# A graph network on one core: the second edge convolution gathers half of its rows by matmul, with its sums split 3 by 9 and some work moved to GpSimd

## The chip, the cores and the metric

The kernel runs on one core of one Trainium2 chip. The metric is the device time of one execution in microseconds (us). Engines are named as in the profile: PE is TensorE's matmul, PEld its weight load, DVE is VectorE, ACT is ScalarE, POOL is GpSimd and SP is the sync engine, which here only issues DMAs. Each engine runs its own list of instructions in order, and they wait for one another on semaphores.

## The reference, cut to what matters

A graph of 3125 nodes and 100000 edges, each node with 16 features. Four layers run one after the other, each followed by a residual sum and a layer norm: a mean of edge features, two edge convolutions (one layer), a third convolution with weights from two edge features, and two rounds of a normalised graph convolution. The edges come sorted by `dst`; `src` is random. The change touches the second edge convolution:

```python
w = _edge_weights(edge_attr, fc1_w1, fc1_b1, fc1_w2, fc1_b2)     # relu(edge_attr @ w1 + b1) @ w2 + b2
wa = w[:, :NS * NS].reshape(E, NS, NS)                            # NS = 16
wb = w[:, NS * NS:].reshape(E, NV, NS)                            # NV = 4
s = s0[dst]
v = v0[dst]
path_a = jnp.einsum('ei,eij->ej', s, wa)
path_b = jnp.einsum('eic,ec,eij->ej', v, sh1, wb) * float(1.0 / np.sqrt(3.0))
msg = (path_a + path_b) * float(1.0 / np.sqrt(NS + NV))
node1 = _seg_mean(msg, src, N)                                    # mean of the edges' messages at each source node
```

## The kernel before

Nodes lie in 25 blocks of 128 (`NB`), edges in 98 steps (`NSUP`) of 8 tiles (`T`) of 128 edges. Both edge convolutions run the same code, with `l` (or `p`) 0 and 1; all per-step buffers are double, chosen by `b = s % 2`, and the loops go over pairs of steps. One step `s` of the second convolution is this.

- SP loads the edge features (`load_eat`) and the node numbers (`load_idx`).
- POOL gathers the rows `s0, v0` of all 8 tiles from a table in DRAM by 8 indirect DMAs, in two halves (`gather_half`, L485), each half when `p_done` says that the buffer has been read two steps ago.
- PE makes the hidden layer of the next step (`hidden`, L802), whose relu is ACT's (L579), then the weights `w` of two tiles at a time (`weights`, L812), and between them the scatter of earlier steps (`scatter_tile`, L796).
- DVE multiplies the gathered vectors with the edge directions and sums over the three coordinates (L1243, L1246), multiplies `w` in PSUM with the rows (`products_of`, L1184, four per step), sums over the inputs (`reduce_half`, L1192, two), and splits each message in a high part that the fp32r matmul takes whole and a low part (`split_half` L1210, `low_half` L1215). `spread_half` (L1224, two per step) multiplies these parts with a one-hot row that says to which of 5 groups of nodes the source belongs (`oh_h`, L1257).
- ACT builds the other half of the source's address, one-hot rows over 640 nodes, as relu(1 - |i - node|): `source_onehots`, L586 and L589, for tiles 0 to 6; DVE makes tile 7 (L1261).
- PE adds the messages to the nodes: `scatter_tile` multiplies the one-hot of a tile, 5 chunks of 128 columns, with the spread parts, 5 x 32 columns, into two PSUM banks. The second half of a step's tiles is scattered two steps later, the first half one step later.

So the order within each engine's list is written out by hand, by the functions named `step` of PE, ACT and DVE. Elsewhere the kernel has the pattern that the change brings in: the mean at the start (L1069, L1074, L763) and the last two rounds (L1479, L675, L681, L919, L935, `window_onehots`) walk, for each step or pair, over the blocks that its sorted `dst` touch: `load_window` reads the first block, the end and a running count from a table in SBUF into registers, a hardware loop runs over the blocks, and for each block one-hot rows are made and matmuls done. The table for single steps (`window_table`, L1029 to L1039) is made after the first convolution.

Of the kernel before, what the change touches and what calls it, by code (L numbers as in the profile page):

```python
# [36 lines left out]
AT = 7  # L37
# [22 lines left out]
assert N > (NB - 1) * P  # L60
assert PAIRS % 2 == 1 and NSUP % 2 == 0 and NSUP % R == 2 and EP >= E and NP_ > N
# [10 lines left out]
def build(nc, a):  # L72
    with ExitStack() as ctx:
# [35 lines left out]
        src_n = sb("src_n", [P, NSUP, T])  # L109
        rhat = sb("rhat", [P, NSUP, T, 3])  # L110
# [28 lines left out]
        oh_h = sb("oh_h", [P, 2, T, NH])  # L139
        oh_e = sb("oh_e", [P, 2, TE, NH])  # L140
# [65 lines left out]
        s_srct = sem("s_srct")  # L206
        s_hfill = sem("s_hfill")
# [22 lines left out]
        s_row = sem("s_row")  # L230
        s_rowv = sem("s_rowv")
# [19 lines left out]
        idx_in = [[sem(f"idx_in{p}_{b}") for b in range(2 if p < 3 else R)] for p in range(5)]  # L251
        gl_in = [[[sem(f"gl_in{p}_{b}_{h}") for h in range(2)] for b in range(2)] for p in range(2)]
# [10 lines left out]
        eat_in = [[sem(f"eat_in{l}_{b}") for b in range(2)] for l in range(2)]  # L263
# [20 lines left out]
        vtab = nc.dram_tensor("vtab", (NSUP, SUP), F16, kind="Internal").ap()  # L284
        vpair = vtab.rearrange("(j b) n -> j (b n)", b=2)
# [24 lines left out]
        def _(sp):  # L310
# [6 lines left out]
            sp.dma_start(row_i, a["src_row"]).then_inc(s_row, 16)  # L317
            for l in range(2):
# [21 lines left out]
            def load_eat(l, b, s):  # L340
                sp.dma_start(eat[0:2 * EK, b, 0:SUP // 2], a["eat"][bass.ds(s, 1), :, :].rearrange("o k n -> k (o n)")).then_inc(eat_in[l][b], 16)

            for p in range(2):
# [8 lines left out]
                store_table(p)  # L352
                if p == 1:
                    sp.wait_ge(s_rowv, 1)
                    sp.dma_start(vtab, row_v).then_inc(s_vtab, 16)
                with sp.Fori(1, PAIRS) as i:
                    for b in range(2):
                        sp.wait_ge(h_mm[p], i * 2 + (b - 1))
                        load_eat(p, b, i * 2 + b)
                        for h in range(2):  # L360
                            sp.wait_ge(gl_in[p][b][h], i * 16 * (T // 2))
                        load_idx(p, b, i * 2 + b)

# [12 lines left out]
            for k in range(2):  # L376
                load_vb(k, k)
                for h in range(2):
                    sp.wait_ge(gl_in[1][k][h], PAIRS * 16 * (T // 2))
                load_idx(2, k, 2 * k)  # L380
# [46 lines left out]
        def _(pool):  # L427
# [3 lines left out]
            nc.gpsimd.memset(ht[:, :, :], 1.0).then_inc(s_hfill, 1)  # L431
# [46 lines left out]

            def gather_half(p, b, seen, h):
                pool.sem_inc(s_step, 1)  # L480
                if h == 0:
                    pool.wait_ge(idx_in[p][b], seen * 16)
# [6 lines left out]
            for p in range(2):  # L489
                pool.wait_ge(s_tab, 16 * (p + 1))  # L490
                for b in range(2):
                    for h in range(2):
                        gather_half(p, b, 1, h)
                with pool.Fori(1, PAIRS) as i:
                    for b in range(2):
                        for h in range(2):
                            pool.wait_ge(p_done[p], i * 8 + (4 * b + 2 * h - 6))
                            gather_half(p, b, i + 1, h)
# [23 lines left out]
        def _(act):  # L522
# [53 lines left out]
            for l in range(2):  # L576
# [5 lines left out]
                def source_onehots(s, b, h):  # L582

                    t0, t1 = 4 * h, min(4 * h + 4, AT)
                    for t in range(t0, t1):
                        nc.scalar.activation(oh5[:, b, t, :], iota_f[:, 0:CW], ACT.Abs,  # L586
                                             bias=src_n[:, bass.ds(s, 1), t]).then_inc(a_abs[l], 1)
                    act.wait_ge(a_abs[l], s * AT + t1)
                    nc.scalar.activation(oh5[:, b, t0:t1, :], oh5[:, b, t0:t1, :].bitcast(F32),  # L589
                                         ACT.Relu, bias=ones[:, 0:1], scale=-1.0).then_inc(a_done[l], 1)  # L590

                def step(s, b, first, last):
# [3 lines left out]
                    if not last:  # L596
                        if not (first and b == 0):
                            act.wait_ge(w_mm[l], s * 4)
                        hidden(s + 1, 1 - b)
                    if not first:  # L600
                        act.wait_ge(sc_mm[l], s * T)
                    source_onehots(s, b, 1)

                if l == 0:
# [1026 lines left out]
```

## Time and profile before

| | us |
|---|---|
| median of three runs | 3978.28 (3973.54 to 3979.9) |
| the profiled execution | 3965.43 |
| its span | 3963.6 |
| PE busy | 3424.5 (86%) |
| DVE busy | 3300.3 (83%) |
| ACT busy | 2902.2 (73%) |
| POOL busy | 2802.3 (71%) |
| mean granted TensorE clock | 0.941 |

The span is the time from the first to the last instruction. Busy time leaves out registers, branches, semaphores and the issue of DMAs, so a POOL that issues indirect DMAs without a break shows as about 76% busy. The second edge convolution runs from about 1337 to 2385 us, a quarter of the span.

### The profile page before, as it was taken

Reading aid. Unit: us, or ns where it says so; the run is one execution under the profiler, and the core shown is the slowest. Engines: PE = TensorE matmul, PEld = TensorE weight load, DVE = VectorE, ACT = ScalarE, POOL = GpSimd, SP = SyncE. Lnnn points to the kernel's source line nnn. Section 1 sums busy time; section 2 is a strip of 40 time slices with the busy share of each in tenths; the row PEclk is TensorE's granted clock in tenths of the full one; section 3 lists DMA queues with packets and bytes.
Section 4 is the critical chain, followed back from the end, with each engine's and each line's share of the span. In section 5 each row is a group of like instructions: output and inputs, shape, how many; then the busy total and the mean of one; then the engine's idle time right before and its main releaser. Section 6 shows DMA issues by size and latency. Waiting matters only on the chain.

```text
span 3963.6 us, 106770 instructions
## 1 busy us (share of the span) xinstructions
PE 3424.5 (86%) x29290; PEld 2897.8 (73%) x29291; DVE 3300.3 (83%) x6445; ACT 2902.2 (73%) x3881; POOL 2802.3 (71%) x2743
## 2 busy tenths in 40 slices
PE   3569999999999699999999996888886888878887
PEld 3448888888888577777777776788885777757776
DVE  6789999999999688888888887888876788768886
ACT  2159999999999599999999994555432567746666
POOL 6557777777777477777777765777654777657774
PEclk9989999999999799999999997887777999989998
DMA  6011111111111321111111111111101222222221
GB/s 82 28 19 24 24 24 24 24 24 24 24 24 24 22 31 29 31 29 31 30 31 31 30 31 25 36 33 33 32 19 26 44 44 44 39 35 43 43 44 29
DMA packets 284087, 125.42 MB, mean 32 GB/s; under 512 B 178942, under 2 KB 258770, under 8 KB 284054
## 3 DMA queue, kind: packets, MB, share of 16 engines
q1 hardware_dynamic: 186838, 89.52, 9.7%
q0 software_dynamic: 83104, 29.07, 8.5%
q10 hardware_dynamic: 14112, 6.43, 0.7%
q8 instruction: 16, 0.26, 0.0%
q14 instruction: 17, 0.14, 0.0%
HBM read 123.01 MB, written 1.78 MB: 31 GB/s over the span
## 4 chain that ended last, share of the span: by engine, by line
PE 34%; POOL 24%; issue 22%; DVE 10%; DMA 3%; DVEq 3%; ACT 3%; ACTq 1%; POOLq 0%; SPq 0%
POOL gb L485 17%; PE ps L796 10%; PE ps L812 10%; POOL gb L475 7%; PE ps L919 4%; PE ps L867 2%; PE ps L802 2%; PE ps L710 2%; PE ps L935 1%; ACT rest L675 1%; DVE rest L1074 1%; DMA eat<-vtab 1%; DMA gb<-table,idx 1%; DVE xt L1184 1%; ACT rest L681 1%
## 5 line engine op out<-in xcount | busy, mean ns | idle before, releaser
L485 POOL DMA_INDIRECT gb<-table,idx x1568 | 1616.8, 1031 | 553.4 <-issue 450.0
L475 POOL DMA_INDIRECT gb<-table,idx x1029 | 1070.4, 1040 | 495.0 <-issue 443.9
L796 PE MATMUL ps<-big,oh 128*128 128x290 f32 (+1 forms) x7840 | 1266.6, 309 | 1.7 <-DVE big L1224 1.7
L796 PEld LDWEIGHTS ps<-big,oh 128*128 128x128 f32 x7840 | 1073.0, 191 | 124.5 <-DVE big L1224 2.2
L812 PE MATMUL ps<-w,ht 128*128 128x320 f32 x3136 | 1007.5, 444 | 106.1 <-DVE xt L1184 104.1
L586 ACT ACTIVATE oh<-iota_f,src_n 128x640 fp32r<-128x640 f32 x1372 | 1024.7, 815 | 0.0
L589 ACT ACTIVATE oh<-oh,ones 128x2560 fp32r<-128x2560 f32 (+1 forms) x392 | 849.5, 2167 | 12.8
L812 PEld LDWEIGHTS ps<-w,ht 128*128 128x128 f32 x3136 | 556.5, 191 | 366.8 <-DVE xt L1184 174.5
L1184 DVE TENSOR_TENSOR xt<-ps,gb 128x640 f32<-128x640 f32 x784 | 642.4, 820 | 77.6 <-PE ps L812 25.9
L1192 DVE TENSOR_REDUCE msg<-xt 128x80 f32<-128x1280 f32 (+1 forms) x392 | 580.4, 1481 | 0.0
L919 PE MATMUL ps<-tabb,oht 128*128 128x240 bf16 x4410 | 515.1, 276 | 47.4 <-DVE mk L1468 29.7
L675 ACT ACTIVATE rest<-rest,dst_f x1220 | 383.0, 389 | 167.1 <-issue 165.1
L919 PEld LDWEIGHTS ps<-tabb,oht 128*128 128x128 bf16 x4410 | 432.0, 102 | 98.0 <-DVE mk L1468 34.8
L1224 DVE TENSOR_TENSOR big<-parts,oh_h 128x1160 fp32r<-128x1160 f32 (+1 forms) x392 | 426.2, 1087 | 0.2
L1453 DVE TENSOR_SCALAR oht<-eat,pid_c 128x640 bf16<-128x640 f16 (+1 forms) x980 | 314.5, 385 | 102.6 <-DMA eat<-vtab 95.3
L681 ACT ACTIVATE rest<-rest,ones x244 | 202.1, 828 | 185.5 <-DVE rest L1479 168.4
L1468 DVE TENSOR_TENSOR mk<-ps,oh_h 128x480 bf16<-128x480 f32 (+1 forms) x490 | 272.6, 595 | 62.9 <-PE ps L919 60.6
L867 PE MATMUL ps<-tabb,oht 128*128 128x80 bf16 x6615 | 301.3, 220 | 25.5 <-ACT oht L630 14.7
L867 PEld LDWEIGHTS ps<-tabb,oht 128*128 128x128 bf16 x6615 | 295.8, 112 | 27.7 <-issue 15.6
L579 ACT ACTIVATE ht<-ps,b 113x512 f32<-113x512 f32 x196 | 134.5, 686 | 157.2 <-PE ps L802 157.2
L710 PE MATMUL ps<-v,oh 128*128 128x96 f32 x1168 | 184.7, 322 | 72.2 <-DVE oh L1058 49.5
L710 PEld LDWEIGHTS ps<-v,oh 128*128 128x128 f32 x1168 | 176.5, 239 | 79.8 <-issue 79.6
(228 smaller groups left out, 2899.9 us busy)
## 6 DMA issues: line engine op xcount, KB each, us to landing
gb<-table,idx POOLq DMA_INDIRECT x2597, 2.4
eat<-in_eat SPq DMA_DIRECT2D x196, 192.0 KB, 2.4
eat<-vtab SPq DMA_DIRECT2D x98, 160.0 KB
eat<-vtab SPq DMA_DIRECT2D x49, 288.0 KB
eat<-vtab SPq DMA_DIRECT2D x98, 128.0 KB
rest<-in_edge_attr ACTq DMA_DIRECT2D x98, 64.0 KB, 1.9
idx<-in_src SPq DMA_DIRECT2D x245, 4.0 KB
idx<-in_dst SPq DMA_DIRECT2D x196, 4.0 KB, 1.5
```

Source lines behind the costliest of these rows:

```text
L475: nc.gpsimd.indirect_dma_start(out=(gb if p == 2 else gr)[:, b, t, 0:tabw[p]], out_offset=None, in_=tabs[p], in_offset=bass.IndirectOffset ...
L485: nc.gpsimd.indirect_dma_start(out=gb[:, b, t, 0:tabw[p]], out_offset=None, in_=tabs[p], in_offset=bass.IndirectOffsetOnAxis(ap=idx[:, b, ...
L586: nc.scalar.activation(oh5[:, b, t, :], iota_f[:, 0:CW], ACT.Abs, bias=src_n[:, bass.ds(s, 1), t]).then_inc(a_abs[l], 1)
L589: nc.scalar.activation(oh5[:, b, t0:t1, :], oh5[:, b, t0:t1, :].bitcast(F32), ACT.Relu, bias=ones[:, 0:1], scale=-1.0).then_inc(a_done[l], 1)
L710: mm = nc.tensor.matmul(out, oh_r[:, h, t, :], rhs_of(h, t), start=False, stop=False, skip_group_check=True)
L796: mm = nc.tensor.matmul(out, oh5[:, b, t, c * P:(c + 1) * P], big[:, b, t, 0:W], start=False, stop=False, skip_group_check=True)
L812: mm = nc.tensor.matmul(ps[:, WPAIR[l][t // 2 % 2] + c, 0:MJ * D], ht[:, b, (t // 2) * P:(t // 2 + 1) * P], w2[l][:, c, :], start=True, st ...
L867: mm = nc.tensor.matmul(ps[:, bank, u * AW:(u + 1) * AW], oht[:, k, c, e:e + P], tabk[:, c, part, :, :], start=(c + part == 0), stop=(c == ...
L919: mm = nc.tensor.matmul(ps[:, 5 + g, (t % 2) * GW:(t % 2 + 1) * GW], oht[:, b, c, t * P:(t + 1) * P], tabc[:, c, :, :], start=(c == 0), st ...
L1184: V.tensor_tensor(pv, wv, repeat(xin, 2, J_), ALU.mult).then_inc(p_done[l], 1)
L1192: V.tensor_reduce(msg[:, b, 4 * h:4 * h + 4, 0:J_], pv, AX.X, ALU.add).then_inc(r_done[l], 1)
L1224: V.tensor_tensor(big[:, b, 4 * h:4 * h + 4, 0:NH * MP[l]].rearrange("p t (h f) -> p t h f", h=NH), repeat(parts[l][:, b, 4 * h:4 * h + 4, ...
```

## The change

In the second convolution only tiles 0 to 3 are still gathered by POOL (4 indirect DMAs a step, in two quarters). The rows of tiles 4 to 7 come from PE: DVE makes, for each node block that the step touches, a one-hot of 128 nodes by 512 edges (`window_onehots`), PE multiplies it with the block's rows in three bf16 parts (`window_rows`, 12 matmuls of 28 columns for a block) into PSUM bank 4, and ACT copies them beside the gathered ones (`copy_rows`). The `dst` numbers come as a broadcast row (`load_drow`), one DMA of 128 KB a step. The source address is split 3 by 9 instead of 5 by 5: one-hots over 384 nodes for all 8 tiles by ACT, 3 chunks of 288 or 256 columns in the scatter, and spread parts of 9 x 32 columns. The vector products and the low parts go from DVE to POOL, where `turn` writes out the order. DVE prepares the new tables once, between the convolutions.

```diff
+NCL = [NC, 3]
+NHL = [NH, 9]
+AT = [7, T]
+G1 = [9, 8, 8]
+WT = T // 2
+WR = 4
...
+            def load_drow(b, s):
+                sp.dma_start(dr[:, b, :], dtab[bass.ds(s, 1), :].broadcast_to([P, WT * P])).then_inc(dr_in[b], 16)
...
+                        if p == 1:
+                            sp.wait_ge(p_done[1], i * 8 + (4 * b - 7))
+                            load_drow(b, i * 2 + b)
...
+            def gather_quarter(b, seen, h):
...
+                for t in (2 * h, 2 * h + 1):
+                    nc.gpsimd.indirect_dma_start(
...
+            def low_half(s, b, h):
+                pool.wait_ge(m_hi[1], s * 2 + h + 1)
+                nc.gpsimd.tensor_tensor(parts[1][:, b, 4 * h:4 * h + 4, D:2 * D], msg[:, b, 4 * h:4 * h + 4, 0:D],
...
+            def vectors(s, b, n):
+                pool.wait_ge(gl_in[1][b][0], n * 16 * (T // 2))
+                pool.wait_ge(gc_done, s + 2)
...
+                nc.gpsimd.tensor_tensor(vprod[:, :, :, :], gb[:, b, :, 0:12].rearrange("p t (j c) -> p t j c", c=3),
+                                        repeat(rh, 2, NV), ALU.mult).then_inc(q_done[1], 1)
...
+                nc.gpsimd.tensor_tensor(dots, vprod[:, :, :, 0], vprod[:, :, :, 1], ALU.add).then_inc(q_done[1], 1)
...
+                nc.gpsimd.tensor_tensor(dots, dots, vprod[:, :, :, 2], ALU.add).then_inc(q_done[1], 1)
...
+            def turn(s, b, n, first, more):
+                if not (first and b == 0):
+                    low_half(s - 1, 1 - b, 1)
+                if more or b == 0:
+                    vectors(s + 1, 1 - b, n + b)
+                if more:
+                    pool.wait_ge(p_done[1], s * 4 + 2)
+                    gather_quarter(b, n + 1, 0)
+                low_half(s, b, 0)
+                if more:
+                    gather_quarter(b, n + 1, 1)
...
                         hidden(s + 1, 1 - b)
+                        if l == 1:
+                            copy_rows(s + 1, 1 - b, first and b == 0)
...
+                def copy_rows(s, b, first):
+                    act.wait_ge(ge_done, s + 1)
...
+                    nc.scalar.activation(gb[:, b, T - WT:T, 0:MF],
...
+                                         ACT.Copy).then_inc(gc_done, 1)
...
+                def window_rows(s, b):
+                    pe.wait_ge(gc_done, s + 1)
...
+                    with pe.Fori(lo, hi) as c:
...
+                        pe.wait_ge(og_ready, off + c + 1)
+                        for t in range(WT):
...
+                            for part in range(3):
+                                mm = nc.tensor.matmul(ps[:, 4, 32 * t:32 * t + MF], oh,
...
+                        mm.then_inc(og_used, 1)
+                    nc.tensor.matmul(ps[:, 4, 480:512], zeros[:, 0:P], zeros[:, 0:32], start=False, stop=False,
+                                     skip_group_check=True).then_inc(ge_done, 1)
...
+                        if l == 1 and g == 1 and not last:
+                            window_rows(s + 1, 1 - b)
                         if g == 2 and not last:
                             pe.wait_ge(h_act[l], s + 1)
                             hidden(s + 1, 1 - b, n + b)
...
+                def window_onehots(s, b, n):
+                    dve.wait_ge(dr_in[b], n * 16)
+                    lo, hi, off = load_window(dve, s)
+                    with dve.Fori(lo, hi) as c:
...
+                        V.tensor_scalar(ohg[:, bass.ds(turn, 1), :].rearrange("p o n -> p (o n)"), dr[:, b, :],
+                                        node_g[:, bass.ds(c, 1)], None, ALU.is_equal).then_inc(og_ready, 1)
...
+                    else:
+                        dve.wait_ge(q_done[1], s * 3 + 3)
                     products_of(s, b, 0, first)
                     if prior:
                         split_half(s - 1, 1 - b, 1, first)
                         spread_half(s - 1, 1 - b, 0, first)
+                    if l == 1 and not last:
+                        window_onehots(s + 1, 1 - b, n + b)
                     products_of(s, b, 1, first)
```

## Rows read from the trace of the kernel before

**Rows 1.** Busy time of each engine (instructions), granted clock, DMA share, GB/s, in one stretch.
```profile
1900.00:1910.00 10.00, 9.48 (x59) 7.67 (x58) 8.54 (x17) 9.71 (x10) 7.83 (x8) 1.00 0.17 32
```

**Rows 2.** Groups by line and shape, 1600 to 2350: busy, mean ns, idle before.
```profile
L485 POOL DMA_INDIRECT gb<-table,idx x578 | 575.4, 995 | 176.1 <-issue 176.1
```

**Rows 3.** Timeline: first products of the first and last step.
```profile
1353.61 1.55 DVE L1184 TENSOR_TENSOR xt<-ps,gb 128x640 f32<-128x640 f32 x2
...
2371.22 0.82 DVE L1184 TENSOR_TENSOR xt<-ps,gb 128x640 f32<-128x640 f32 x1 [0.23 <-DVE gb L1246]
```

**Rows 4.** Groups by line and shape, 0 to 400: the wide spread of convolution one.
```profile
L1224 DVE TENSOR_TENSOR big<-parts,oh_h 128x1160 fp32r<-128x1160 f32 x27 | 36.7, 1358 | 0.0
```

**Rows 5.** Timeline of block loops: mean stage (L1069, L763), last rounds (L1479, L1453, PE).
```profile
201.21 0.23 DVE L1069 TENSOR_SCALAR rest<-dst_f,rest 128x16 f16 x1 [0.44 <-DVE rest L1074]
...
203.75 0.23 DVE L1069 TENSOR_SCALAR rest<-dst_f,rest 128x16 f16 x1 [0.98 <-DVE rest L1074]
...
206.86 1.09 PEld L763 LDWEIGHTS ps<-rest 128*128 128x128 bf16 x16 [0.91 <-issue]
...
3306.82 1.54 DVE L1453 TENSOR_SCALAR oht<-eat,pid_c 128x512 bf16<-128x512 f16 x5 [1.23 <-DMA eat<-vtab]
...
3309.72 0.52 PEld L935 LDWEIGHTS ps<-mk,rest 128*128 x12
...
3310.30 0.56 DVE L1479 TENSOR_TENSOR rest<-dst_f,rest  x1 [0.28 <-issue]
3310.45 0.10 PEld L925 LDWEIGHTS ps<-zeros 128*128 128x128 bf16 x1 [0.21 <-issue]
```

**Rows 6.** Timeline of a step at full clock: PE, and ACT's relu.
```profile
1904.07 1.34 PE L812 MATMUL ps<-w,ht 128*128 128x320 f32 x4 [0.52 <-DVE xt L1184]
...
1905.01 1.48 PE L796 MATMUL ps<-big,oh 128*128 128x160 f32 x10
...
1906.33 1.06 PE L802 MATMUL ps<-eat,w 128*128 128x512 f32 x2
...
1907.43 0.69 ACT L579 ACTIVATE ht<-ps,b 113x512 f32<-113x512 f32 x1 [0.26 <-PE ps L802]
```

**Rows 7.** Timeline in convolution one: weight loads of the scatter with 290 columns.
```profile
1005.45 1.53 PEld L796 LDWEIGHTS ps<-big,oh 128*128 128x128 f32 x10
```

**Rows 8.** Timeline: small tensor operations of POOL, and a copy of ACT.
```profile
133.00 0.50 POOL L453 TENSOR_TENSOR xt<-rhat  x1
...
134.40 0.56 POOL L457 TENSOR_TENSOR rn<-rn,xt  x1 [0.18 <-POOL rn L455]
...
100.33 0.43 ACT L550 ACTIVATE rest<-rest 128x256 bf16<-128x256 f32 x1
```

**Rows 9.** Timeline: one subtraction of POOL beside a running DVE and without.
```profile
101.61 1.11 POOL L445 TENSOR_TENSOR rest<-rest 128x256 bf16<-128x256 f32 x1
...
105.42 0.65 POOL L445 TENSOR_TENSOR rest<-rest 128x256 bf16<-128x256 f32 x1
```

**Rows 10.** Timeline of PE after two long idle times near the convolution's start.
```profile
1366.34 1.70 PE L812 MATMUL ps<-w,ht 128*128 128x320 f32 x4 [2.71 <-DVE xt L1184]
...
1381.98 2.50 PE L812 MATMUL ps<-w,ht 128*128 128x320 f32 x4 [4.13 <-DVE xt L1184]
1383.81 2.72 PE L796 MATMUL ps<-big,oh 128*128 128x160 f32 x10
1386.33 1.73 PE L802 MATMUL ps<-eat,w 128*128 128x512 f32 x2
```

**Rows 11.** The same columns as rows 1, in stretches after those idle times.
```profile
1368.00:1370.00 2.00, 2.00 (x12) 2.00 (x11) 1.95 (x3) 0.84 (x1) 1.39 (x3) 0.50 0.86 11
1370.00:1372.00 2.00, 2.00 (x8) 1.11 (x7) 1.30 (x4) 0.59 (x2) 1.57 (x2) 0.85 0.84 11
...
1386.00:1388.00 2.00, 2.00 (x6) 1.18 (x6) 1.06 (x2) 0.00 (x0) 1.57 (x2) 0.58 0.28 12
```

More of the change, by code:

```diff
@@ L36 @@
 CW = NC * P
-AT = 7
+NCL = [NC, 3]
+NHL = [NH, 9]
+AT = [7, T]
+SBANK = [[0, 1, 2, 3, 4], [0, 1]]
+G1 = [9, 8, 8]
+SUM1 = [(0, 0), (1, 0), (1, 8 * 2 * D)]
+LD = [2, 1]
+HALVES = [2, 1]
+WT = T // 2
+WR = 4
 WPAIR = [[6, 6], [2, 6]]
@@ L230, in build @@
         s_row = sem("s_row")
+        s_thirds = sem("s_thirds")
+        s_drowv = sem("s_drowv")
+        dr_in = [sem(f"dr_in{b}") for b in range(2)]
+        og_ready = sem("og_ready")
+        og_used = sem("og_used")
+        ge_done = sem("ge_done")
+        gc_done = sem("gc_done")
         s_rowv = sem("s_rowv")
@@ L262, in build @@
         sc_done = {p: sem(f"sc_done{p}") for p in (3, 4)}
-        eat_in = [[sem(f"eat_in{l}_{b}") for b in range(2)] for l in range(2)]
+        eat_in = [sem(f"eat_in{b}") for b in range(2)]
         h_mm = [sem(f"h_mm{l}") for l in range(2)]
@@ L352, in _ @@
                 store_table(p)
+                if p == 0:
+                    sp.wait_ge(s_drowv, 1)
+                    sp.dma_start(dtab, drow_v).then_inc(s_vtab, 16)
                 if p == 1:
+                    sp.wait_ge(s_vtab, 16)
+                    sp.wait_ge(s_accd, 2)
+                    for b in range(2):
+                        load_drow(b, b)
                     sp.wait_ge(s_rowv, 1)
@@ L377, in _ @@
                 load_vb(k, k)
-                for h in range(2):
-                    sp.wait_ge(gl_in[1][k][h], PAIRS * 16 * (T // 2))
+                sp.wait_ge(gl_in[1][k][0], PAIRS * 16 * (T // 2))
                 load_idx(2, k, 2 * k)
@@ L491, in _ @@
+            pool.wait_ge(s_tab, 16)
+            for b in range(2):
+                for h in range(2):
+                    gather_half(0, b, 1, h)
+            with pool.Fori(1, PAIRS) as i:
                 for b in range(2):
                     for h in range(2):
[L493 to L498, printed above, removed]
+                        pool.wait_ge(p_done[0], i * 8 + (4 * b + 2 * h - 6))
+                        gather_half(0, b, i + 1, h)
@@ L499, in gather_pair @@
+            for b in range(2):
+                for h in range(2):
+                    gather_quarter(b, 1, h)
+            vectors(0, 0, 1)
+            for b in range(2):
+                turn(b, b, 1, True, True)
+            with pool.Fori(1, PAIRS - 1) as i:
+                for b in range(2):
+                    turn(i * 2 + b, b, i + 1, False, True)
+            for b in range(2):
+                turn(NSUP - 2 + b, b, PAIRS, False, False)
+            low_half(NSUP - 1, 1, 1)
             def gather_pair(i, k):
@@ L598, in step @@
                             act.wait_ge(w_mm[l], s * 4)
+                        if l == 1 and first and b == 0:
+                            copy_rows(0, 0, True)
                         hidden(s + 1, 1 - b)
+                        if l == 1:
+                            copy_rows(s + 1, 1 - b, first and b == 0)
                     if not first:
@@ L777, in _ @@
             for l in range(2):
-                W = NH * MP[l]
+                W = NHL[l] * MP[l]
                 if l == 0:
                     pe.wait_ge(s_node, 1)
-                for bk in range(5 if l == 0 else 2):
+                for bk in SBANK[l] if l == 0 else SBANK[l] + [4]:
                     zero_bank(bk)
@@ L825, in step @@
                                 scatter_tile(s - 1, 1 - b, t - 4)
+                        if l == 1 and g == 1 and first and b == 0:
+                            window_rows(0, 0)
+                        if l == 1 and g == 1 and not last:
+                            window_rows(s + 1, 1 - b)
                         if g == 2 and not last:
@@ L1248, in step @@
+                if l == 1:
+                    dve.sem_inc(og_ready, BIAS)
+                    window_onehots(0, 0, 1)
+                def step(s, b, n, first, last=False):
+                    prior = not (first and b == 0)
+                    if l == 0:
+                        dve.wait_ge(gl_in[p][b][0], n * 16 * (T // 2))
+                    else:
+                        dve.wait_ge(q_done[1], s * 3 + 3)
                     products_of(s, b, 0, first)
@@ L1281, in _ @@
                     step(b, b, 1, True)
-                with dve.Fori(1, PAIRS) as i:
+                with dve.Fori(1, PAIRS - l) as i:
                     for b in range(2):
                         step(i * 2 + b, b, i + 1, False)
+                if l == 1:
+                    for b in range(2):
+                        step(NSUP - 2 + b, b, PAIRS, False, b == 1)
                 split_half(NSUP - 1, 1, 1, False)
                 spread_half(NSUP - 1, 1, 0, False)
-                low_half(NSUP - 1, 1, 1)
+                if l == 0:
+                    low_half(NSUP - 1, 1, 1)
                 spread_half(NSUP - 1, 1, 1, False)
```

182 lines of the change are left out of this document (118 added, 64 removed).

## The prediction, made before the changed kernel was run

> **What bounds the kernel now.** I read the page's busy line first, then the busy times inside the second edge convolution, then its groups by line, and last the timeline of single steps. The whole-span shares hide what matters: inside the convolution four engines are nearly full at once, ACT 9.71 of 10 us, PE 9.48, DVE 8.54, at a granted clock of 1.00 [rows 1]. What ends last is POOL. Its indirect gathers take 0.995 us, and before each stands 0.30 us that the view puts down to issue and to no other engine: (575.4 + 176.1) / 578 = 1.30 us each, 8 a step, 10.4 us [rows 2]. The first products of the first and the last step are 1017.6 us apart [rows 3], so 97 steps took **10.49 us** each. To gain, a step must become shorter than that.
>
> **The change: what each engine then has to do in a step.** POOL: 4 gathers x 1.30 = 5.2 us, three vector operations, 1.96 us from the start of the first to the end of the last where POOL already runs such a row (133.00 to 134.96 [rows 8]), and two low parts of some 0.5 us: 8.2 us, 2.2 less. ACT falls too: its one-hots cover 8 x 384 instead of 7 x 640 columns, about a third less of work that nearly fills it [rows 1], and it gains a copy of 112 columns (0.33 us; 256 take 0.43 [rows 8]). PE: the scatter goes from 40 matmuls of 160 columns, 1.32 us per ten (1905.01 to 1906.33 [rows 6]), to 24 of at most 288, 0.154 each by the 290-column row [rows 7]: 5.3 to 3.7 us; 12 small ones are added for each block. DVE loses its vectors, low parts and the one-hot of tile 7, but each spread grows from 640 to 1152 columns, 1.36 us [rows 4], and it gains the block loop: 0.31 us for a one-hot of 512 (1.54 / 5 [rows 5]) and the loop's own time. With starts 0.08 us closer than the durations, its list is 4 products x 0.74, 2 spreads x 1.28, 2 reductions x 1.40, 0.4 of small ones and some 1.3 for the loop: 10.0 us. Read engine by engine, nothing exceeds 10.0 us and the change would gain a little. That isn't how I forecast it, since each list also contains a wait on another.
>
> **The loop through four engines.** Follow one step. DVE's one-hots for step s+1 stand in step s, behind the spread of step s-1. PE's `window_rows` for s+1 waits for them, with the weights of tiles 4 to 7, two scatters and `hidden` queued behind it. ACT's `copy_rows` stands behind the relu of that `hidden`. POOL's vectors of s+1 wait for the copy, and behind them stand a quarter of gathers and the low part of step s. DVE's next spread waits for that low part, and its next one-hots stand behind that spread. So the circle closes once a step, and its length is a floor for the step. Its terms:
> - Spread of 1152 columns: 1.36 [rows 4].
> - Loop entry and one-hot. Entry with the register load has cost 0.98 us of idle DVE in the mean stage, and 0.28 in the last rounds where the load came earlier [rows 5]; part of it can run while the spread does. Between 0 and 0.98; I take 0.45, near the second row, as the spread is long. With the one-hot 0.31: 0.76.
> - PE: 0.1 to start, 12 small matmuls, between 0.043 each (12 in 0.52) and 0.068 (16 in 1.09); I take 0.7; the loop's exit and the closing zero matmul 0.21 + 0.10 [rows 5]: 1.11.
> - Weights, two scatters, `hidden`, until the relu starts: 3.36 now (1904.07 to 1907.43 [rows 6]); ten scatter matmuls (1.32) become six (0.92): 2.96.
> - ACT: relu 0.69 [rows 6] and copy 0.33: 1.02. The copy lies between 0.2 (half of the 256-column row) and that row's 0.43.
> - POOL: vectors 1.96 and 0.07 to start, two gathers 2.60, low part 0.5 and 0.05 to DVE: 5.18.
>
> Sum 12.39. 24 crossings of block borders in 98 steps add a second block to a quarter of the steps, with 0.44 of loop time [rows 5] and 0.31 each: 0.19. **12.6 us**, against 10.49. Between the ends of the unknown terms (11.3 with the loop entry hidden, fast matmuls and a low part of 0.3; 14.7 with all of them slow) it stays above. DVE, 10.0, then waits over 2 us a step, and the removed POOL and DVE work lies beside that wait and is worth nothing. What could break the circle, POOL's first quarter of gathers (2.60) ahead of the vectors, is not done.
>
> **What the clock adds.** In such a step PE has some 9.5 us of work and then stands idle in `window_rows` for 2.6 to 3 us, in one piece. Near the convolution's start there are two such pieces, 2.71 and 4.13 us [rows 10], and after both the granted clock was at half, 1.2 instead of 2.4 GHz: 0.50 in full stretches, until about 1370.6 and 1387.7 by the shares 0.85 and 0.58 [rows 11], that is 4.3 and 5.7 us after PE resumed. At half, weights took 1.83 us (1381.98 to 1383.81), ten scatter matmuls 2.52, `hidden` 1.73 [rows 10]. So the PE part of the circle, 4.07 us, would be about 2.1 + 1.83 + 6 x 0.252 + 1.77 = 7.2 at half. With the first 0.4 us still at full and half for 4 more, it is 0.4 + 4.0 + (1 - 0.10 - 0.56) x 4.07 = 5.8: **+1.7**, between 0 (no drop) and +3.1 (all at half). The idle piece stays as long, since PE's own work grows with it, so it recurs every step. Step: 14.3 us.
>
> **What hides and what doesn't.** The broadcast row (one DMA of 128 KB a step) is requested a whole step ahead and costs nothing; late, it would stand in front of the one-hots at the circle's start. The table preparation on DVE (three passes over 784 columns, five over 700) lies in the idle time before the first gathers land. The first step waits for the three POOL operations too: +3. A conversion before the first convolution: +0.5. The last two steps have no gathers, so their circle is 2.6 shorter.
>
> **The sum**, against the profiled execution's 3965.4: 95 x (14.3 - 10.49) = 362; 2 x (11.7 - 10.49) = 2; +3.5. 368 together: 4333. The median of the runs shown stands 12.9 us above the profiled one, so 4346; I say **4345**.
>
> **Rivals.**
> 1. *The clock stays at full* although PE idles 2.6 us a step. Then the step is 12.6: 95 x 2.11 - 1 + 3.5 = 203, or 4181. For it: the idle piece is a little shorter than either that the rows show. Against: both of them were followed by half clock. The Trainium skill, "TensorE: Matmul & The Clock Gate", section "What's actually happening", says "For modeling, the ramp penalty is <1% of a typical kernel span", which speaks for this case, an estimate of under 40 us by that rule in place of the 160 between the two cases.
> 2. *POOL's operations are slowed by DVE.* The same subtraction of 256 columns took 0.65 us and, beside a DVE operation, 1.11 [rows 9]. If vectors and low part run so, their 2.46 us become 4.1, the step 15.95: 4345 + 95 x 1.65 = 4500. Against: in the circle they run while DVE reduces or waits, not while it spreads. The Trainium skill, "GPSIMD Engine Reference", section "Key points", says that GpSimd shares its SBUF interfaces with VectorE and contends with instructions that read two SBUF inputs; the spread is one, the reduction is none, so by that rule the slow price would fall on few of them.
> 3. *Not slower: PE takes the queued weights, scatters and `hidden` ahead of the waiting `window_rows`.* Its place is PE's queue behind the wait for the one-hots. The relu is then done before the rows are, 2.96 + 0.31 + 0.69 drop out of the circle, 8.6 is left, no idle piece arises, and DVE's 10.0 us decide: 97 x (10.0 - 10.49) + 3.5 = -44, or 3934. It decides once the circle is below DVE's list. Against: in every step shown PE's matmuls start in the order written [rows 6].
>
> **How the numbers follow.** Forecast 0.60 (4250 to 4450, by the circle's likelier terms), clock at full 0.22 (4055 to 4250), POOL slowed 0.10 (4450 to 4565), not slower 0.08. The range **4100 to 4490** leaves out the third rival, the fast end of the first (circle at 11.3) and the slow half of the second, together under 2 in 10. About 0.2%, 8 us, is what a measurement can tell from no change. From the third rival come faster 0.06 and same 0.02 (its gain is gone at a DVE list of 10.45), from the others slower 0.92, of which I move 0.02 to the first two for causes that I don't see: 0.07, 0.03, 0.90.
>
> **What would show it.** Right: first products of successive steps 14 to 15 us apart; PE's longest idle before the window matmuls, released by DVE's one-hot, 2.5 to 3 us; DVE's spread waiting for POOL's low part; POOL's first vector operation waiting for ACT's copy; a granted clock well under 1 inside the convolution. Wrong: steps near 12.6 with the clock at 1.00 (first rival); POOL's vector rows near 0.8 us each (second); `hidden` ahead of the window matmuls, or a DVE without waits (third). The forecast fails altogether if the low part does not stand behind the gathers on POOL, or if a step's circle closes over two steps.

## The result and the profile after

The changed kernel took **4315.09 us** (median of 3 runs, 4310.45 to 4334.41) against 3978.28: **1.0871 times as long, interval 1.0844 to 1.0897**, 337 us slower. The prediction was 4345. The profiled execution is the one of 4310.45 us, with a span of 4308.6.

The page of the changed kernel (busy time, granted clock in 40 slices), then the stretch view with the columns of [rows 1], over 400 us of the second edge convolution:

```profile
PE 3569.9 (83%) x29383; PEld 2951.5 (69%) x29384; DVE 3375.1 (78%) x6085; ACT 2704.7 (63%) x4077; POOL 2563.0 (59%) x2841
...
PEclk9999999999997888888888888788776899989998
```

```profile
1900.00:2300.00 400.00, 323.90 (x1718) 244.99 (x1717) 276.72 (x356) 232.88 (x348) 156.51 (x261) 0.87 0.12 28
```

Inside the convolution no engine is full any more: PE 81%, DVE 69%, ACT 58%, POOL 39%, at a granted clock of 0.87, where [rows 1] had 1.00 and ACT at 97%. POOL, the bound before, now has most time to spare, and still the step is longer: the engines wait for each other.

The first products of the first and last step, from the timeline, as in [rows 3]:

```profile
1363.96 0.82 DVE L1333 TENSOR_TENSOR xt<-ps,gb 128x640 f32<-128x640 f32 x1 [6.32 <-POOL gb L568]
...
2708.81 0.81 DVE L1333 TENSOR_TENSOR xt<-ps,gb 128x640 f32<-128x640 f32 x1
```

1344.85 / 97 = **13.86 us a step** in the mean, against 10.49. The median of the 97 distances is 13.46 (below: the *ordinary step*); steps with a second block are longer (a step whose edges touch two node blocks passes the block loops of DVE and PE twice; there are 24 of them). One ordinary step in the timeline (start, duration, engine, line, operation; in brackets idle time before it and what ended it):

```profile
1905.57 1.42 DVE L1373 TENSOR_TENSOR big<-parts,oh_g 128x1152 fp32r<-128x1152 f32 x1 [1.16 <-PE ps L919]
...
1907.04 0.35 DVE L1384 TENSOR_SCALAR rest<-rest,node_g 128x512 f16 x1
...
1907.78 0.90 PE L952 MATMUL ps<-rest 128*128 x12 [2.15 <-DVE rest L1384]
...
1908.93 1.48 PE L935 MATMUL ps<-w,ht 128*128 128x320 f32 x4
1909.86 1.88 PE L919 MATMUL ps<-big,oh 128*128 128x288 f32 x6
...
1911.54 1.91 PE L925 MATMUL ps<-eat,w 128*128 128x512 f32 x2
...
1913.48 0.69 ACT L685 ACTIVATE ht<-ps,b 113x512 f32<-113x512 f32 x1 [5.23 <-PE ps L925]
1914.07 0.26 ACT L719 ACTIVATE gb<-ps 128x112 f32<-128x112 f32 x1
...
1914.52 0.37 POOL L562 TENSOR_TENSOR vprod<-gb,rhat 128x96 f32<-128x96 f32 x1 [6.36 <-ACT gb L719]
...
1915.29 0.26 POOL L568 TENSOR_TENSOR gb<-gb,vprod 128x32 f32<-128x32 f32 x1
...
1916.27 0.98 POOL L539 DMA_INDIRECT gb<-table,idx  x1 [0.71 <-issue]
...
1916.92 0.81 DVE L1333 TENSOR_TENSOR xt<-ps,gb 128x640 f32<-128x640 f32 x1
...
1917.55 0.94 POOL L539 DMA_INDIRECT gb<-table,idx  x1 [0.30 <-issue]
...
1918.52 0.33 POOL L555 TENSOR_TENSOR parts<-msg,parts 128x64 fp32r<-128x64 f32 x1
...
1919.04 1.36 DVE L1373 TENSOR_TENSOR big<-parts,oh_g 128x1152 fp32r<-128x1152 f32 x1 [1.21 <-PE ps L919]
```

This is the predicted circle, in its order: spread, one-hots (L1384), window matmuls (L952), weights, scatters and `hidden` (L935, L919, L925), relu, copy (L719), vectors (L562 to L568), two gathers (L539), low part (L555), spread. It closes in 1919.04 - 1905.57 = 13.47 us. PE's idle piece of 2.15 us is released by the one-hots, POOL's first vector operation waits 6.36 us for the copy. The weights, scatters and `hidden` behind the idle piece take 1.48, 1.88 and 1.91 us; at full clock they take 1.34, 1.14 and 1.02 (pe_fill, below).

One reading needs care. The view puts the spread's wait down to PE's scatter (L919). The low part ends at 1918.85, and the spread starts 0.19 later; the scatter whose count the spread waits for ran in an earlier step. Another step of the same trace says more on this, and on the clock:

```profile
1836.89 1.36 DVE L1373 TENSOR_TENSOR big<-parts,oh_g 128x1152 fp32r<-128x1152 f32 x1 [1.14 <-POOL parts L555]
...
1839.14 0.87 PE L952 MATMUL ps<-rest 128*128 x12 [2.16 <-DVE rest L1384]
...
1840.27 1.34 PE L935 MATMUL ps<-w,ht 128*128 128x320 f32 x4
...
1843.26 0.69 ACT L685 ACTIVATE ht<-ps,b 113x512 f32<-113x512 f32 x1 [3.82 <-PE ps L925]
```

Here the view names POOL's low part for the same wait, with the same 0.19 us between. And the clock didn't fall behind an idle piece of 2.16 us: from the weights to the relu it is 2.99 us instead of 4.55, and the step is 11.8 us long. Of the 73 steps with one block 12 are like this, 11.5 to 11.8 us long; in the other 61 the clock fell. The runs below test the low part and the clock by edits.

### The profile page after: what moved, and what is told of

Same layout as the page of the kernel before. It is cut to its first block, busy times and chain, and to the rows that moved or that the text cites. A ratio compares the mean times of both kernels' runs of the same rounds, so it can differ in the third digit from the quotient of the medians.

```text
span 4308.6 us, 111081 instructions
## 1 busy us (share of the span) xinstructions
PE 3569.9 (83%) x29383; PEld 2951.5 (69%) x29384; DVE 3375.1 (78%) x6085; ACT 2704.7 (63%) x4077; POOL 2563.0 (59%) x2841
## 3 DMA queue, kind: packets, MB, share of 16 engines
HBM read 130.43 MB, written 1.88 MB: 31 GB/s over the span
## 4 chain that ended last, share of the span: by engine, by line
PE 51%; issue 18%; DVE 11%; POOL 8%; DVEq 5%; ACT 2%; DMA 2%; ACTq 1%; POOLq 0%; SPq 0%
PE ps L935 17%; PE ps L919 14%; POOL gb L529 6%; PE ps L925 5%; PE ps L1065 4%; PE ps L1013 3%; PE ps L952 3%; DVEq L343 2%; PE ps L830 2%; PE ps L1081 2%; DVE xt L1333 1%; DVE rest L1220 1%; ACT rest L795 1%; DVE rest L1384 1%; DMA eat<-vtab 1%
## 5 line engine op out<-in xcount | busy, mean ns | idle before, releaser
L529 POOL DMA_INDIRECT gb<-table,idx x1029 | 1073.0, 1043 | 486.7 <-issue 429.0
L919 PE MATMUL ps<-big,oh 128*128 128x290 f32 (+1 forms) x6272 | 1195.6, 336 | 3.1 <-DVE big L1373 3.1
L935 PE MATMUL ps<-w,ht 128*128 128x320 f32 x3136 | 1066.3, 465 | 36.9 <-DVE xt L1333 34.5
L919 PEld LDWEIGHTS ps<-big,oh 128*128 128x128 f32 x6272 | 971.1, 200 | 141.2 <-issue 24.9
L549 POOL DMA_INDIRECT gb<-table,idx x784 | 839.4, 1071 | 270.0 <-issue 212.1
L693 ACT ACTIVATE oh<-iota_f,src_n 128x384 fp32r<-128x384 f32 (+1 forms) x1470 | 928.3, 703 | 0.0
L935 PEld LDWEIGHTS ps<-w,ht 128*128 128x128 f32 x3136 | 590.5, 202 | 329.3 <-DVE xt L1333 105.5
L696 ACT ACTIVATE oh<-oh,ones 128x1536 fp32r<-128x1536 f32 (+2 forms) x392 | 733.7, 1872 | 12.8
L539 POOL DMA_INDIRECT gb<-table,idx x392 | 378.2, 965 | 188.1 <-issue 130.3
L562 POOL TENSOR_TENSOR vprod<-gb,rhat 128x96 f32<-128x96 f32 x98 | 36.4, 372 | 662.1 <-ACT gb L719 662.1
L1373 DVE TENSOR_TENSOR big<-parts,oh_g 128x1152 fp32r<-128x1152 f32 x196 | 268.2, 1368 | 118.9 <-PE ps L919 87.6
L1013 PE MATMUL ps<-tabb,oht 128*128 128x80 bf16 x6615 | 304.9, 221 | 29.0 <-ACT oht L750 14.7
```

The source lines that it names most:

```text
L529: nc.gpsimd.indirect_dma_start(out=(gb if p == 2 else gr)[:, b, t, 0:tabw[p]], out_offset=None, in_=tabs[p], in_offset=bass.IndirectOffset ...
L539: nc.gpsimd.indirect_dma_start(out=gb[:, b, t, 0:MF], out_offset=None, in_=tabs[1], in_offset=bass.IndirectOffsetOnAxis(ap=idx[:, b, t:t + ...
L549: nc.gpsimd.indirect_dma_start(out=gb[:, b, t, 0:tabw[p]], out_offset=None, in_=tabs[p], in_offset=bass.IndirectOffsetOnAxis(ap=idx[:, b, ...
L693: nc.scalar.activation(oh5_l[l][:, b, t, 0:cw], iota_f[:, 0:cw], ACT.Abs, bias=src_nl[l][:, bass.ds(s, 1), t]).then_inc(a_abs[l], 1)
L696: nc.scalar.activation(oh5_l[l][:, b, t0:t1, 0:cw], oh5_l[l][:, b, t0:t1, 0:cw].bitcast(F32), ACT.Relu, bias=ones[:, 0:1], scale=-1.0).the ...
L919: mm = nc.tensor.matmul(ps[:, bank, at:at + w], oh5_l[l][:, b, t, c * P:(c + 1) * P], big[:, b, t, 0:w], start=False, stop=False, skip_gro ...
```

## The experiments

Theory: the circle, with the order of work on POOL and PE in it, and the clock that falls behind PE's idle piece. Rivals: the engines' own longer lists (DVE's block loop and spread of 1152); the clock as a mere sign; the scatter as what the spread waits for. Each kernel is the changed kernel with the edit shown, and ratios are against the kernel before on the same chip (medians 3969 to 3972).

| run | time, us | ratio to before (interval) | ordinary step | mean step |
|---|---|---|---|---|
| changed kernel | 4315 | 1.0871 (1.0844 to 1.0897) | 13.46 | 13.86 |
| quarters_between | 4604 | 1.1585 (1.1565 to 1.1605) | 16.94 | 16.99 |
| pe_fill | 4185 | 1.0545 (1.0514 to 1.0576) | 11.86 | 12.67 |
| low_on_dve | 4060 | 1.0233 (1.021 to 1.0256) | 10.42 | 11.35 |
| gather_first | 4057 | 1.0209 (1.019 to 1.0227) | 10.42 | 11.28 |
| hidden_first | 4013 | 1.0098 (1.008 to 1.0115) | 10.60 | 10.85 |
| all_three | 3998 | 1.0079 (1.0057 to 1.0102) | 9.83 | 10.68 |
| onehots_early | 3968 | 0.9996 (0.9981 to 1.0012) | 10.07 | 10.40 |
| both_low_dve | 3903 | 0.9821 (0.9803 to 0.984) | 9.23 | 9.73 |
| rows_last | 3900 | 0.9809 (0.9785 to 0.9834) | 9.11 | 9.59 |
| both_orders | **3892** | 0.9816 (0.9791 to 0.984) | 9.13 | 9.61 |

**quarters_between**: two more gathers into the circle, the same work on every engine.

```diff
-                low_half(s, b, 0)
                 if more:
                     gather_quarter(b, n + 1, 1)
+                low_half(s, b, 0)
```

> The other way: POOL's second quarter of gathers, too, stands between the vectors and the low part of tiles 0 to 3. The amount of work is the same on every engine. Circle theory: two more gathers, 2.6 to 2.8 us, enter the circle, step 13.9 + 2.7 = 16.6 us, 97 x 2.7 = 260 more: 4540 to 4600; PE's idle piece before the window matmuls grows from 2.2 to about 4.9 us. Rival, that DVE's list is the bound: 4290 to 4340, since POOL has 5 us to spare in a step.

4604, 289 us more, 2.98 a step (289 / 97), just above what was expected; the two spreads that its timeline shows start 16.99 us apart. From its timeline:

```profile
1902.53 1.37 DVE L1373 TENSOR_TENSOR big<-parts,oh_g 128x1152 fp32r<-128x1152 f32 x1 [3.55 <-POOL parts L555]
...
1904.74 0.89 PE L952 MATMUL ps<-rest 128*128 x12 [4.54 <-DVE rest L1384]
...
1905.89 2.50 PE L935 MATMUL ps<-w,ht 128*128 128x320 f32 x4
...
1919.52 1.36 DVE L1373 TENSOR_TENSOR big<-parts,oh_g 128x1152 fp32r<-128x1152 f32 x1 [3.58 <-POOL parts L555]
```

Here the view names POOL's low part as what the spread waits for, PE idles 4.54 us, and its weights then run at half (2.50). POOL's amount of work didn't change; only its place in the order did. A list as the bound is excluded.

**gather_first**: the opposite edit, two gathers out of the circle.

```diff
-                if more or b == 0:
-                    vectors(s + 1, 1 - b, n + b)
                 if more:
                     pool.wait_ge(p_done[1], s * 4 + 2)
                     gather_quarter(b, n + 1, 0)
+                if more or b == 0:
+                    vectors(s + 1, 1 - b, n + b)
```

> POOL's first quarter of gathers, with its wait, stands ahead of the vectors. Circle theory: two gathers (2.8 us with the gaps between them) leave the circle, since they run while PE, ACT and the copy are on their way; 13.9 - 2.8 = 11.1 us, and with a shorter idle piece on PE the clock comes back in part, down to DVE's list of 10.0. Step 10.0 to 11.1 us, time 3930 to 4060. Rival, that DVE's longer list itself (wider spread, block loop) is the bound: nothing changes, 4290 to 4340, as POOL does the same work in another order. Rival, that the clock alone is the loss: the order on POOL changes only the length of PE's idle piece, clock near 1.00 and about 4150.

4057. The time and the ordinary step of 10.42 are inside what was expected, the mean step of 11.28 is just above it (11.1). Its timeline shows what is late next:

```profile
1904.97 0.91 PE L952 MATMUL ps<-rest 128*128 x12 [0.83 <-DVE rest L1384]
...
1906.12 1.34 PE L935 MATMUL ps<-w,ht 128*128 128x320 f32 x4
...
1910.18 0.82 DVE L1333 TENSOR_TENSOR xt<-ps,gb 128x640 f32<-128x640 f32 x1 [0.59 <-PE ps L935]
...
1912.44 0.81 DVE L1333 TENSOR_TENSOR xt<-ps,gb 128x640 f32<-128x640 f32 x1
...
1913.34 1.34 DVE L1373 TENSOR_TENSOR big<-parts,oh_g 128x1152 fp32r<-128x1152 f32 x1
...
1914.61 0.41 DVE L1384 TENSOR_SCALAR rest<-rest,node_g 128x512 f16 x1
```

A second circle, between DVE and PE alone: one-hots, window matmuls, weights, scatters, `hidden`, weights of the last tiles, the last products (1910.18, which wait for them), reduction, first products of the next step (1912.44), spread, one-hots. It closes in 10.43 us, and in the changed kernel, at its clock, it was only 1.21 us behind the first one: the spread's idle time at 1919.04 is all that lay between them.

**low_on_dve** undoes one part of the change: POOL's `low_half` is taken out, DVE's runs in both layers.

```diff
-                    if prior and l == 0:
+                    if prior:
                         low_half(s - 1, 1 - b, 1)
...
-                    if l == 0:
-                        low_half(s, b, 0)
+                    low_half(s, b, 0)
```

> One part of the change undone: DVE computes its low parts of tiles 0 to 7 again (two small subtractions a step), POOL has gathers and vectors only. Circle theory: the spread no longer stands behind two gathers on POOL, but it could start only 1.2 us earlier anyway, since DVE itself (products, reduction, products) is done just 1.2 us before the low part arrives; the two subtractions cost 0.4 to 0.5 of that. Step 13.5 - 0.7 = 12.8 us at half clock, and 11 if the shorter idle piece leaves the clock at full: time 4080 to 4250. Rival, that the spread's wait is for PE's scatter, as the trace names it: DVE's list only becomes longer, 4330 to 4390.

4060, better than expected, with the same ordinary step as gather_first, 10.42. Two edits on different engines that both take the gathers off the path to the spread end at the same second circle. That the wait named in the trace was for PE's scatter is excluded: that wait was untouched here, and the spread's idle time is gone.

**pe_fill** tests the clock alone: work that changes no value in PE's idle piece.

```diff
+                    for u in range(8):
+                        nc.tensor.matmul(ps[:, 4, :], zeros[:, 0:P], zeros[:, :], start=False, stop=False,
+                                         skip_group_check=True)
                     lo, hi, off = load_window(pe, s)
```

> Eight matmuls of 512 zero columns are added to the bank of the window rows right behind its zero matmul, 1.7 us of work that changes no value, in the idle piece of 2.2 us before the window matmuls. Circle theory with the clock as a term of it: the granted clock stays at 1.00, weights to relu takes 3.0 instead of 4.6 us, step 12.2 to 12.5, time 4140 to 4180, although PE does 14% more. Rival, that the clock is only a sign of the waiting and not in the circle: 4290 to 4340, or more.

4185, 130 us less for more work, though 5 above what was expected, as the clock came to 0.97 and not 1.00; ordinary step 11.86, 1.60 less. The stretch 1500 to 2300 (columns as above), then the timeline:

```profile
1500.00:2300.00 800.00, 743.04 (x4232) 529.18 (x4231) 608.44 (x776) 509.86 (x763) 342.82 (x571) 0.97 0.14 31
```

```profile
1904.94 1.89 PE L945 MATMUL ps<-zeros 128*128 128x512 bf16 x8
...
1907.27 0.88 PE L955 MATMUL ps<-rest 128*128 x12 [0.44 <-DVE rest L1387]
...
1908.39 1.34 PE L935 MATMUL ps<-w,ht 128*128 128x320 f32 x4
...
1909.33 1.14 PE L919 MATMUL ps<-big,oh 128*128 128x288 f32 x6
...
1910.31 1.02 PE L925 MATMUL ps<-eat,w 128*128 128x512 f32 x2
...
1911.37 0.69 ACT L685 ACTIVATE ht<-ps,b 113x512 f32<-113x512 f32 x1 [3.65 <-PE ps L925]
```

From the weights to the relu it is 2.98 us in place of 4.55. So the clock is a term of the circle, 1.6 us of it in a step where it falls; 1.7 was predicted. The 12 steps of the changed kernel that kept the full clock, at 11.5 to 11.8 us, say the same without any added work.

**hidden_first**: rival 3 of the prediction, made on purpose.

```diff
-                        if l == 1 and g == 1 and not last:
-                            window_rows(s + 1, 1 - b)
...
                             hidden(s + 1, 1 - b, n + b)
+                            if l == 1:
+                                window_rows(s + 1, 1 - b)
```

> In PE's step the window matmuls of the next step stand behind its hidden matmul, so relu and the products' weights no longer wait for DVE's one-hots. Circle theory: weights, six scatter matmuls, hidden and relu (4.6 + 0.7 us) leave the circle, 13.9 - 5.3 = 8.6, below DVE's list of 10.0 us, which decides: step 10.0 to 10.4, time 3930 to 3985; DVE has nearly no idle time left and the granted clock is 0.95 or more. Rival, that DVE's longer list is already the bound now: 4290 to 4340.

4013, a miss on the slow side: DVE still idles. Timeline:

```profile
1906.15 1.42 DVE L1373 TENSOR_TENSOR big<-parts,oh_g 128x1152 fp32r<-128x1152 f32 x1 [1.16 <-POOL parts L555]
...
1907.62 1.01 PE L919 MATMUL ps<-big,oh 128*128 128x288 f32 x6 [0.89 <-DVE big L1373]
...
1910.74 0.26 ACT L719 ACTIVATE gb<-ps 128x112 f32<-128x112 f32 x1 [0.52 <-PE ps L956]
...
1911.20 1.46 POOL L562 TENSOR_TENSOR vprod<-gb,rhat 128x96 f32<-128x96 f32 x1 [2.46 <-ACT gb L719]
```

The scatters ahead of `hidden` wait for the spread themselves, and the window matmuls now stand behind both. So scatters, `hidden` and the gathers stay in a circle of 10.6; only weights and relu left it. In this circle rival 2 of the prediction does show: the vectors now run beside DVE's spread (from 1911.08), and the first of them takes 1.46 us (also the median over 1400 to 2280) in place of 0.37.

**onehots_early**: a third way to cut the circle, on DVE.

```diff
+                    if l == 1 and not last:
+                        window_onehots(s + 1, 1 - b, n + b)
                     if prior:
                         split_half(s - 1, 1 - b, 1, first)
                         spread_half(s - 1, 1 - b, 0, first)
-                    if l == 1 and not last:
-                        window_onehots(s + 1, 1 - b, n + b)
```

> On DVE the block loop for step s+1 stands ahead of the cast and the wide spread of step s-1, right behind the first products of step s; nothing else moves. Circle theory: the one-hots no longer wait for POOL's low part, so gathers (2.8) and spread (1.4) leave the path to the window matmuls. What is left of the circle is vectors, first products, one-hots, window matmuls, weights, scatter, hidden, relu and copy: 1.1 + 0.8 + 0.5 + 0.4 + 0.9 + 0.3 + 3.0 to 4.6 + 1.0 = 8.0 to 9.6 us, below the lists of DVE and PE (9.3 to 9.7 us in the runs so far without their waits). Ordinary step 9.7 to 10.4, steps with a second block 1.7 to 3 longer as in the other runs: mean 10.2 to 11.0, time 3960 to 4040. Rival, that DVE waits for PE's scatter and not for POOL's low part, as the trace names it: the same spread still waits and PE's queue is unchanged, 4290 to 4340.

3968, the time of the kernel before within the interval: moving one loop up by two instructions gives back the whole loss.

**both_orders**: the diffs of gather_first and hidden_first together, each opening what was left of the other's circle.

> The first quarter of gathers ahead of the vectors on POOL, and the window matmuls behind hidden on PE. Circle theory: after either edit alone a second, longer-lived circle of 10.4 to 10.6 us was left: with the gathers moved, DVE's one-hots, window matmuls, weights, products, reduction, products, spread; with hidden moved, the POOL gathers, spread, scatter, hidden, window matmuls. Each edit opens the other's circle, so the lists decide: PE 9.6 to 9.8 us in an ordinary step, DVE 9.3. With a second block in about 30 steps at 1 to 1.7 us: mean 10.0 to 10.3, time 3935 to 3975. Rival, that 10.4 is already DVE's own list (block loop and wide spread): no gain over the better of the two alone, 4000 to 4020.

3892, faster than expected and 1.8% below the kernel before. **all_three** adds the diff of onehots_early to it:

> Both orders and the early one-hots together. Circle theory: nothing is left to gain if PE's list is the bound with both orders: within 15 us of that kernel, 3930 to 3975. Rival, that second blocks still stand in a circle between DVE's block loop and PE: early one-hots hide DVE's part of it, some 0.5 us in 30 steps, up to 30 us less: 3905 to 3945.

3998, 107 us *slower* than both_orders, against both expectations. A step of both_orders, then one of all_three, in the timeline:

```profile
1903.82 0.81 DVE L1333 TENSOR_TENSOR xt<-ps,gb 128x640 f32<-128x640 f32 x1
...
1905.55 0.62 POOL L555 TENSOR_TENSOR parts<-msg,parts 128x64 fp32r<-128x64 f32 x1
1905.91 0.41 DVE L1384 TENSOR_SCALAR rest<-rest,node_g 128x512 f16 x1
1906.24 0.81 DVE L1333 TENSOR_TENSOR xt<-ps,gb 128x640 f32<-128x640 f32 x1
...
1908.26 0.45 PE L952 MATMUL ps<-rest 128*128 x12
...
1912.83 0.81 DVE L1333 TENSOR_TENSOR xt<-ps,gb 128x640 f32<-128x640 f32 x1
```

```profile
1902.28 0.81 DVE L1333 TENSOR_TENSOR xt<-ps,gb 128x640 f32<-128x640 f32 x1
...
1903.39 0.35 DVE L1384 TENSOR_SCALAR rest<-rest,node_g 128x512 f16 x1 [0.30 <-issue]
...
1904.12 1.45 POOL L555 TENSOR_TENSOR parts<-msg,parts 128x64 fp32r<-128x64 f32 x1
...
1905.31 0.82 DVE L1333 TENSOR_TENSOR xt<-ps,gb 128x640 f32<-128x640 f32 x1
...
1911.99 0.81 DVE L1333 TENSOR_TENSOR xt<-ps,gb 128x640 f32<-128x640 f32 x1
```

Neither DVE waits for another engine in these steps, so both steps are DVE's own list: 9.01 us (1903.82 to 1912.83) and 9.71. From the first products to the second ones it is 2.42 us with the block loop behind the 1.35-us spread, 3.03 with it behind the 0.82-us products: 0.30 of that is loop entry that the longer instruction had covered. The rest lies in starts that follow less closely, and why isn't shown. This accounts for half of the 107 us only: the 73 steps with one block are 0.73 longer in the mean (53 us), the 24 with two blocks 2.09 (50 us), and what those lose wasn't tested. In these runs, with the circle open, the place of the loop that was worst is the better one.

**both_low_dve** adds the diff of low_on_dve to both_orders, to test that DVE is the bound there:

> Both orders as in both_orders (3892, ordinary step 9.1 us), and DVE computes the low parts again. If DVE's own list is the bound there (its timeline shows 9.0 us of instructions back to back), two more subtractions of 0.22 us each make the step 9.5 to 9.6 and the time 3930 to 3945. Rival, that POOL with low parts beside DVE's spread, or PE, is the bound: POOL has less to do, 3870 to 3895.

3903 and 9.23 us: the step grows, as for DVE as the bound, but by 0.10 instead of 0.4, and the totals' intervals overlap. Inconclusive by time; the two subtractions take only some 0.13 us each between the starts of their neighbours.

**rows_last** moves the window matmuls of both_orders behind the last scatters of PE's step:

```diff
                             hidden(s + 1, 1 - b, n + b)
-                            if l == 1:
-                                window_rows(s + 1, 1 - b)
+                        if l == 1 and g == 3 and not last:
+                            window_rows(s + 1, 1 - b)
```

> As both_orders, but the window matmuls stand behind the last weights and scatters of PE's step, not ahead of them. Ordinary steps, if DVE's list is the bound: unchanged, 9.1. In the 24 steps with a second block (10.5 to 11.8 us with both_orders) the second pass of PE's loop no longer delays DVE's last products, but the copy, and with it the vectors and the next first products, comes 1.6 us later and has only some 1.5 us to spare: 0.5 to 1.5 us less in each of them, 3860 to 3885. Rival, that the copy is then late in every step: 9.1 becomes 9.5 to 10, 3930 to 3980.

3900, mean step 9.59 against 9.61: no gain. What the second block no longer costs the last products, the later copy costs the next first ones; the step behind it is then often 9.4 to 10.8.

## Why the forecast held, and where its steps were off

The forecast case, a circle that closes once a step and a clock that drops behind PE's idle piece, is what happened. Not all its signs came as named: steps were to be 14 to 15 us apart and PE's idle piece 2.5 to 3 us, and the ordinary step is 13.46 with a median idle piece of 2.17. Its terms, predicted and read off the step above by starts and ends:

| term | predicted | measured |
|---|---|---|
| spread, loop entry, one-hot (1905.57 to 1907.39) | 2.12 | 1.82 |
| PE start, window matmuls, loop exit (to 1908.93) | 1.11 | 1.54 |
| weights to relu, with the clock (to 1913.48) | 2.96 + 1.7 | 4.55 |
| relu, copy (to 1914.52) | 1.02 | 1.04 |
| vectors (to 1915.55) | 2.03 | 1.03 |
| two gathers (to 1918.52) | 2.60 | 2.97 |
| low part (to 1919.04) | 0.55 | 0.52 |
| sum | 14.09 | 13.47 |
| other steps with one block, mean against this one | 0 | -0.29 |
| second blocks, mean over steps | 0.19 | 0.68 |
| mean step | 14.3 | 13.86 |

- **Mis-sized most: the vectors**, at half the price. They were priced by POOL rows of other shapes [rows 8]; the three operations of 96 and 32 columns take 0.37, 0.24 and 0.26.
- **Loop entry** (0.45 taken, range 0 to 0.98): DVE's one-hot starts 1.47 us behind the start of a 1.42-us spread, so nearly all of it is covered. The end of the range was right, not the value.
- **Window matmuls**: 0.39 to start and 0.90, above the upper row (0.075 each, not 0.068).
- **The clock** was taken to fall in every step. It fell in 61 of the 73 steps with one block; the 12 others make most of the -0.29.
- **Second blocks** were the step with the wrong working: 0.44 + 0.31 was DVE's share only. The 24 such steps take 15.93 us in the mean and the 73 others 13.18, so a second block cost 2.75, not 0.75. PE passes its loop a second time, too. In gather_first such steps mostly take 13.5 us in place of 10.42:

```profile
2414.55 0.88 PE L952 MATMUL ps<-rest 128*128 x12 [0.83 <-DVE rest L1384]
...
2416.22 0.94 PE L952 MATMUL ps<-rest 128*128 x12 [0.80 <-issue]
...
2417.38 2.50 PE L935 MATMUL ps<-w,ht 128*128 128x320 f32 x4
```

  0.80 of loop and 0.94 of matmuls on PE, and 1.16 more for weights that run at half (2.50 against 1.34).
- **The list below the circle was wrong.** I let DVE's 10.0 us decide once the circle is open (rival 3, 3934). DVE's list is 9.0 (both_orders), since the loop's entry is covered there and the loop costs some 0.4, not 1.3. And each single cut of the circle met something else at 10.1 to 10.6 (a second circle in gather_first, low_on_dve and hidden_first; not looked into for onehots_early), which the prediction didn't name; the sentence that the first quarter of gathers ahead of the vectors would break the circle holds for that circle only. Neither touched the forecast, as both lie below 13.5.
- **What lies outside the steps**: predicted 3.5 us; the span grew by 345.0 and the steps by 327.2, so it was 17.8. Of that, the first products came 10.35 later, 8.2 of it already at the end of the first convolution (its first operation behind it starts at 1330.15 instead of 1321.98), and 7.4 lies behind the last step's first products. Neither was traced further; among the edited kernels, whose first convolution is the same, the first products start between 1362 and 1369.

**Rival 1** (full clock, 4181) fell: 0.87, and pe_fill, which does keep the clock up (0.97), took 4185, with extra work in it. The Trainium skill, "TensorE: Matmul & The Clock Gate", section "What's actually happening", puts the ramp penalty at under 1% of a typical kernel span; here it is 130 of 4315 us, 3%, because the clock falls again in most steps. **Rival 2** (POOL slowed by DVE, 4500) did not decide: the vectors take 0.37 and the low part 0.33, beside products or an idle DVE (by [rows 9] its 4.1 us should have been 4.2). **Rival 3** needed an edit, and then gave 4013; its 8.6 us also took scatters and `hidden` out of the circle, and they stayed in it. The ends given for the circle, 11.3 and 14.7, don't come out of the terms named with them: the low one adds up to 11.8, the high one to 13.3, or 15.1 with POOL slowed. Inside the forecast, errors of both signs partly cancelled: vectors -1.0, spread to one-hots -0.3; window matmuls +0.4, gathers +0.4, second blocks +0.5, the steps that kept the full clock -0.3. In sum the steps took 37 us less than predicted, and what lies outside them 14 more; that 4345 lies so near 4315 is in part luck.

## What to carry to other kernels

Work taken from the engine that is the bound gains nothing if the step then closes a circle through several engines; write down, for each wait, what its engine still has queued ahead of and behind it, and add the circle up before the lists. After a circle is cut, look for the next one: here a second stood 1.2 us behind the first, two cuts that were each slower than the old kernel gave 3892 together, and a third that alone gave back the whole loss cost 107 us on top of them. The loop's entry showed as 0.30 us behind a short instruction of its engine and not at all behind a long one, so the best place of a loop depends on which bound is left.

## What the runs showed of the hardware

- PE's clock after short idle pieces. After one idle piece of about 0.8 us ahead of the window matmuls, in gather_first's steps with one block, the weights behind ran at full clock, 1.34, in 69 of 73 steps. After two such pieces of 0.83 and 0.80 with 0.88 us of small matmuls between they took 2.50, and in all 24 steps of this kind between 1.69 and 2.50. It isn't a clean border: in low_on_dve five steps with a single piece of 0.81 to 0.85 were slowed, too, as were 2 here, and in the changed kernel 12 pieces of 1.9 to 2.2 us left the clock up.
- The same 12 window matmuls take 0.88 to 0.91 us behind a wait and 0.45 in a step of both_orders (1908.26), where their one-hots had been ready for 1.9 us. That isn't the reason: in all_three they take 0.89 (1907.21) with one-hots ready for 3.5 us, and the weights behind them run at full clock in both. What decides isn't shown.
- POOL's subtraction of 64 columns takes 0.33 us, 0.62 where part of it runs beside DVE's spread, and 1.45 where it starts just behind the spread's start (all_three, 1904.12); beside the reduction it takes 0.32. The Trainium skill, "GPSIMD Engine Reference", section "Key points", says that GpSimd contends with VectorE's instructions that read two SBUF inputs; the runs agree, as the spread reads two and the reduction one.
